# Five blocks merged into one, with the first contexts projected inside attention

## What was changed

All five stages become one block: each engine's programs of the five stages are strung together, and a semaphore wait stands where a later stage reads or overwrites what another engine leaves behind (`s_zb` ahead of the first scores, `s_yc` ahead of the first slots). SP loads contexts 0 and 1 in attention's last unit but one, each load with the waits for the stores that it needs; the wait for all stores is gone. In the last unit TensorE turns context 0 after pair 1, projects it after pair 2, and turns context 1 ahead of pair 3's values; ScalarE copies the first. The PSUM banks of mix are renamed to ones that are free by then. The last unit's context store is issued ahead of the first expert's weights, which now come between later context loads, `w1` after load 4 and `w2` after load 8; the splitting of `w1` into high and low parts moves from steps 1 to 4 of mix to steps 4 to 7. Re-indented lines are not shown.

```diff
-        def load_contexts(sp, i, par):
+        def load_contexts(sp, i):
+            par, last = i % 2, min((i * UB + UB - 1) // AB, AU - 1)
+            sp.wait_ge(s_cst[0], (last // 2 + 1) * CST + 16)
+            if last > 0:
+                sp.wait_ge(s_cst[1], (last + 1) // 2 * CST)
             src = c_d[bass.ds(i * UT, UT), :].rearrange("(u t) e -> t u e", u=2)
             sp.dma_start(cN[par][:], src).then_inc(s_c_in[par], 16)
...
 # attend, SyncE, body of a unit
                             load_v(sp, i + 1, 1 - par)
+                    if isinstance(i, int) and i == AU - 2:
+                        load_contexts(sp, 0)
+                        load_contexts(sp, 1)
                         store_contexts(sp, i - 1, 1 - par)
                     over_units(sp, body, AU)
-                    sp.wait_ge(s_cst[0], CST + 16)
-                    sp.wait_ge(s_cst[1], CST)
-                    load_contexts(sp, 0, 0)
-                    load_contexts(sp, 1, 1)
...
 # attend, ScalarE, behind a pair's exponent
+                        if isinstance(i, int) and i == AU - 1 and q == 1:
+                            mix_copy(act, 0)
...
 # attend, TensorE
+                    final = isinstance(i, int) and i == AU - 1
                         for q in range(AQ):
...
+                        if final and q == 3:
+                            mix_opening(pe, q)
                             values(i, par, q)
+                        if final and q < 3:
+                            mix_opening(pe, q)
+                pe.wait_ge(s_zb, 6)
                     scores(0, 0, 0)
...
 # mix
-            o_ps, x2T_ps, cT_ps = (bank[0], bank[4]), bank[1], bank[2]
-            g_ps = bank[3][0:TT, 0:NT * E]
-            route = (bank[7], bank[2])
+            o_ps, x2T_ps, cT_ps = (bank[0], bank[2]), bank[3], bank[1]
+            g_ps = bank[4][0:TT, 0:NT * E]
+            route = (bank[7], bank[1])
...
+            def opening(pe, q):
+                if q == 1:
+                    pe.wait_ge(s_sub, AU * AQ - 1)
+                    turn_context(pe, 0)
+                elif q == 2:
+                    project(pe, 0)
+                elif q == 3:
+                    turn_context(pe, 1)
...
 # mix, SyncE
-                    sp.dma_start(w1s[:], w1[0].rearrange("(k p) n -> p k n", p=P)).then_inc(s_w1, 16)
-                    sp.dma_start(w2s[:], w2[0].rearrange("(k p) n -> p k n", p=P)).then_inc(s_w2, 16)
-                    store_contexts(sp, AU - 1, (AU - 1) % 2)
-                    sp.wait_ge(s_cst[0], AU // 2 * CST + 16)
-                    sp.wait_ge(s_cst[1], (AU // 2 - 1) * CST)
                     for i in range(NU - 2):
-                        if i == 1:
-                            sp.wait_ge(s_cst[1], AU // 2 * CST)
                         sp.wait_ge(s_cT, i + 1)
-                        load_contexts(sp, i + 2, i % 2)
+                    load_contexts(sp, i + 2)
+                    if i == 0:
+                        store_contexts(sp, AU - 1, (AU - 1) % 2)
+                    if i == 2:
+                        sp.dma_start(w1s[:], w1[0].rearrange("(k p) n -> p k n", p=P)).then_inc(s_w1, 16)
+                    if i == 6:
+                        sp.dma_start(w2s[:], w2[0].rearrange("(k p) n -> p k n", p=P)).then_inc(s_w2, 16)
...
 # mix, GpSimd (and ScalarE alike)
-                        if 1 <= s <= 4:
-                            low_w1_first(s - 1)
+                    if 4 <= s <= 7:
+                        low_w1_first(s - 4)
...
 # mix, TensorE
-                    turn_context(0)
-                    turn_context(1)
-                    project(0, 0)
-                    project(0, 1)
-                    turn_context(2)
                     for s in range(NU):
                         if s + 1 < NU:
-                            project(s + 1, 0)
-                            project(s + 1, 1)
+                        project(pe, s + 1)
+                    if s == 0:
+                        turn_context(pe, 2)
...
 # combine, VectorE
+                dve.wait_ge(s_yc, E * 4)
                     tile_slots(0, 0)
...
+        with nc.allow_non_contiguous_dma(reason="bias columns"), nc.Block() as block:
+            @block.sync
+            def _(sp):
+                embed_sync(sp)
+                attend_sync(sp)
+                mix_sync(sp)
+                expert_sync(sp)
+                combine_sync(sp)
 # and the other engines likewise
```

More of the change, by code:

```diff
@@ L383, in body @@
[L383 to L392, removed]
-                        last.then_inc(s_hP, 1)
-                        if lag:
-                            turn_normed(i - 1)
-                        if not last_unit(i):
-                            patches(i + 1, 1 - par, uses + par)
-                        if lag:
-                            project(i - 1)
@@ L546, in build, with body @@
-        with ExitStack() as ctx:
+                        last.then_inc(s_qk, 1)
+                def body(i, par, uses):
+                    lag = not (isinstance(i, int) and i == 0)
+                    pe.wait_ge(s_pTl, (i + 1) * 3)
+                    pe.wait_ge(s_h, i)
+                    for u in range(2):
+                        for k in range(KF):
+                            for a, b in PARTS:
+                                last = nc.tensor.matmul(h_ps[0:TT, u * D:(u + 1) * D], pT[a][:, k, u * TT:(u + 1) * TT],
+                                                        wT[b][:, k, :], start=(k == 0 and (a, b) == PARTS[0]),
+                                                        stop=(k == KF - 1 and (a, b) == PARTS[-1]))
+                    last.then_inc(s_hP, 1)
+                    if lag:
+                        turn_normed(i - 1)
+                    if not last_unit(i):
+                        patches(i + 1, 1 - par, uses + par)
+                    if lag:
+                        project(i - 1)
@@ new lines, in tensor, with scalar, patches, copy_normed @@
+                patches(0, 0, 1)
+                over_units(pe, body)
+                turn_normed(NU - 1)
+                project(NU - 1)
+            def scalar(act):
+                act.wait_ge(s_wTt, 1)
+                for k in range(3):
+                    nc.scalar.activation(wT[0][:, 2 * k:2 * k + 2, :], bank[k][:].rearrange("p (k n) -> p k n", k=2),
+                                         ACT.Copy).then_inc(s_wTc, 1)
+                def patches(i):
+                    for k in range(3):
+                        act.wait_ge(s_pT, i * 3 + k + 1)
+                        for gg in range(2):
+                            src, dst = patch_block(k, gg)
+                            last = nc.scalar.activation(dst[0], src, ACT.Copy)
+                        last.then_inc(s_pTc, 1)
+                def copy_normed(j):
+                    act.wait_ge(s_x1T, j + 1)
+                    nc.scalar.activation(x1Ts[0][:], x1T_ps[:, 0:2 * UT].rearrange("p (k t) -> p k t", k=2),
+                                         ACT.Copy).then_inc(s_x1Tc, 1)
+                def queries_keys(j):
+                    act.wait_ge(s_qkst, j * 64)
+                    for n, (dst, ps, scale) in enumerate(((qs, q_ps, HD ** -0.5), (ks, k_ps, 1.0))):
+                        act.wait_ge(s_qk, j * 2 + n + 1)
+                        for h in range(KD):
+                            nc.scalar.activation(dst[:, h, :], ps[:, h * UT:(h + 1) * UT], ACT.Identity,
+                                                 bias=colb[:, n, h:h + 1], scale=scale).then_inc(s_qkc, 1)
+                def body(i, par, uses):
+                    lag = not (isinstance(i, int) and i == 0)
+                    if lag:
+                        copy_normed(i - 1)
+                    if not last_unit(i):
+                        patches(i + 1)
+                    if lag:
+                        queries_keys(i - 1)
+                patches(0)
+                act.wait_ge(s_wts, WTS * 16)
+                act.wait_ge(s_bq4, 1)
+                over_units(act, body)
+                copy_normed(NU - 1)
+                queries_keys(NU - 1)
@@ L789, in build, with mix @@
         s_st, s_stc = sem("weights_turned"), sem("weights_copied")
-        with ExitStack() as ctx:
+        def mix():
+            ctx = ExitStack()
             cT = [sb(ctx, f"cT{k}", [P, KD, UT]) for k in range(2)]
@@ new lines, in mix, with copy_context, turn_context @@
+            ctx.close()
+            def copy_context(act, i):
+                act.wait_ge(s_cT, i + 1)
+                if i >= 2:
+                    act.wait_ge(s_o, (i - 1) * 2)
+                nc.scalar.activation(cT[i % 2][:], cT_ps[:, 0:2 * UT].rearrange("p (k t) -> p k t", k=2),
+                                     ACT.Copy).then_inc(s_cTc, 1)
+            def turn_context(pe, i):
+                pe.wait_ge(s_c_in[i % 2], (i // 2 + 1) * 16)
+                pe.wait_ge(s_cTc, i)
+                for h in range(KD):
+                    for u in range(2):
```

(191 more changed lines are left out.)

1623 lines of the change are left out of this document (702 added, 921 removed).

## What the kernel has to compute

```python
h = tok(x, W, b)                                   # (64, 36, 256)
n = layernorm(h)
Q, K, V = n @ wq + bq, n @ wk + bk, n @ wv + bv    # each reshaped to (B*16, 36, 16)
ctx = softmax(Q @ K.T / 4) @ V                     # reshaped back to (64, 36, 256)
h = h + layernorm(ctx @ wo + bo + n) * gamma + beta
t = layernorm(h)
probs = softmax(t @ gate_w)                        # (64, 36, 8)
top_p, top_idx = top_k(probs.T, 9)                 # per image and expert
xin = take(t, top_idx)
y = gelu(xin @ w1) @ w2 * top_p[..., None]
h = h + zeros.at[b, top_idx].add(y)
```

## The kernel as it stood

| what | value |
|---|---|
| time, median of 3 runs | 605.12 us (603.0 to 605.64) |
| the profiled execution's own time | 603.56 us |
| its span | 601.0 us |
| mean granted clock of TensorE | 0.935 |
| PE busy | 521.9 us (87%) |
| DVE busy | 396.2 us (66%) |
| ACT busy | 252.5 us (42%) |
| POOL busy | 241.8 us (40%) |
| DMA | 52.64 MB in 138848 packets, 111544 of them under 512 B |

### Profiler output for the unedited kernel

How to read it: one execution, slowest core, us unless ns; L and a number is a source line. 1 busy time by engine, 2 the same in 40 slices (tenths; PEclk the granted TensorE clock), 3 DMA queues, 4 the chain that set the end, 5 groups by cost and what they waited for, 6 DMA issues and landing times. The chain is left out here.

```text
span 601.0 us, 12555 instructions
## 1 busy us (share of the span) xinstructions
PE 521.9 (87%) x4366; PEld 468.4 (78%) x4366; DVE 396.2 (66%) x939; ACT 252.5 (42%) x544; POOL 241.8 (40%) x213
## 2 busy tenths in 40 slices
PE   2589998996589888568888989999999999999897
PEld 2589998985246555447768779999999999999875
DVE  1678888875448667239995539487695957857343
ACT  2223444431358556205534655335263443534132
POOL 2024232235298775015423435544446554452000
PEclk9789999999779999669985979999999999999999
DMA  5507768669737776751100242223222223300054
GB/s 174 168 8 129 106 129 124 110 94 121 96 90 96 95 125 66 158 107 58 31 1 25 64 136 80 71 72 117 93 70 70 70 72 100 107 2 0 2 141 127
DMA packets 138848, 52.64 MB, mean 88 GB/s; under 512 B 111544, under 2 KB 133308, under 8 KB 138812
## 3 DMA queue, kind: packets, MB, share of 16 engines
q1 hardware_dynamic: 138812, 52.17, 41.5%
HBM read 38.01 MB, written 14.14 MB: 87 GB/s over the span
## 5 line engine op out<-in xcount | busy, mean ns | idle before, releaser
L1296 PE MATMUL bank<-xin_hi,w_hi 128*128 128x324 f32 (+1 forms) x256 | 77.4, 302 | 2.8 <-DVE xin_lo L1367 2.8
L1296 PE MATMUL bank<-xin_lo,w_hi 128*128 128x324 f32 (+1 forms) x256 | 77.9, 304 | 0.0
L1296 PE MATMUL bank<-xin_hi,w_lo 128*128 128x324 f32 (+1 forms) x256 | 77.2, 302 | 0.0
L1309 PE MATMUL bank<-hidden_hi,w_lo 128*128 128x324 f32 (+1 forms) x256 | 75.7, 296 | 0.0
L1309 PE MATMUL bank<-hidden_hi,w_hi 128*128 128x324 f32 (+1 forms) x256 | 75.7, 296 | 0.0
L1309 PE MATMUL bank<-hidden_lo,w_hi 128*128 128x324 f32 (+1 forms) x256 | 75.5, 295 | 0.0
L225 POOL TENSOR_TENSOR Kbd<-mk,Kc 128x1152 f32<-128x1152 f32 x32 | 67.8, 2149 | 18.1 <-ACT Kc L665 15.6
L1351 POOL TENSOR_TENSOR w_lo<-w2s,w_hi 128x256 fp32r<-128x256 f32 x64 | 54.4, 858 | 50.0 <-ACT w_hi L1331 49.3
L1386 DVE TENSOR_TENSOR hidden_lo<-hidden,hidden_hi 128x252 fp32r<-128x252 f32 (+1 forms) x128 | 73.7, 576 | 0.0
L1335 ACT ACTIVATE hidden<-bank 128x252 f32<-128x252 f32 (+1 forms) x128 | 52.7, 411 | 45.6 <-DVE hidden_lo L1386 28.2
L1345 POOL TENSOR_TENSOR w_lo<-w1s,w_hi 128x512 fp32r<-128x512 f32 x28 | 45.0, 1637 | 48.1 <-ACT w_hi L1322 48.1
(11 more groups left out here) (152 smaller groups left out, 1268.3 us busy)
## 6 DMA issues: line engine op xcount, KB each, us to landing
w1s<-in_L_ffn_w SPq DMA_DIRECT2D x8, 1024.0 KB, 4.9
w2s<-in_L_ffn_w SPq DMA_DIRECT2D x8, 1024.0 KB, 5.4
xraw<-in_x SPq DMA_DIRECT2D x30, 216.0 KB
v_scratch<-vs SPq DMA_DIRECT2D x11, 216.0 KB
q_scratch<-qs SPq DMA_DIRECT2D x22, 108.0 KB, 4.7
k_scratch<-ks SPq DMA_DIRECT2D x22, 108.0 KB, 6.4
cN<-c_scratch SPq DMA_DIRECT2D x11, 216.0 KB
qst<-q_scratch SPq DMA_DIRECT2D x8, 288.0 KB, 4.4
```

Of the source, the lines that this page charges most:

```text
L1296: last = nc.tensor.matmul(bank[i % 4][:, 0:HS[n]], w1p[a][:, k, m * P:(m + 1) * P], xp[b][:, k, OFF[n]:OFF[n] + HS[n]], start=(k == 0 and ...
L1309: last = nc.tensor.matmul(bank[4 + 2 * n + f][:, 0:HS[n]], w2p[a][:, m, f * P:(f + 1) * P], hp[b][:, m, OFF[n]:OFF[n] + HS[n]], start=(m = ...
```

## Forecast, written ahead of the run

Unchanged chains pace each stage, so the gain was sought at the handovers, where every engine waits for the slowest: 4 + 11 + 3 = 18 us, and 605.12 - 18 = 587 us, range 580 to 594.

## On the chip

New time over old: 0.9711, so faster.

The kernel now takes 587.16 us (median of 4, 584.87 to 587.33) where the kernel before took 604.06 us beside it: a ratio of 0.9711, with a 95% interval of 0.9673 to 0.975, or 16.9 us less by the medians. The profiled execution took 587.33 us, with a span of 585.4 us against 601.0.

The account below looks back on a forecast made before the run.

Parts of the forecast that it names:

- Embed to attend, 4 us: Handover from embed to attention: scores began 5.5 us after the cleared banks were done; 4 us counted as gain.
- Attend to mix, 11 us: Main term, handover from attention to mix: unit 1 measured 13.7 us earlier, less a late context load; 11 us counted.
- The TensorE work in the last pairs: End of attention: projecting unit 0 there puts TensorE work ahead of the last values, estimated at 4 us.
- Unit 2's or 3's contexts may come some 2 to 3 us late: Start of mix: a context load behind the last store lands late, by some 2 to 3 us.
- Mix to experts, 3 us: Handover from mix to experts: 2.76 us of TensorE idle time goes, 3 us with a little clock.
- The last handover, nil: Handover from experts to combine, the last between stages: priced at no gain.
- The other side, 610 us: Slower case: both weight loads hold contexts up 9.30 us each, inserted TensorE work costs 4 us; slower by over 0.5%: 0.03.

## Afterwards

### Why the total came out right, and two of its terms did not

The prediction was 587 us, from three terms: 4 us for the handover from embed to attend, 11 us from attend to mix, 3 us from mix to the experts. Measured: 587.16 us. That the total holds is luck: the second term came out some 7 us short, the third about 4 us over, and what is left is within what two executions of one kernel differ by. In what follows, a context load is the DMA that fetches the attention output of one of mix's units, and a unit is measured when VectorE begins to take its mean and variance.

**The main cause.** The gain of 16.9 us has two parts of about the same size. One is the order of the transfers: with the last context store ahead of the first expert's weights as the only change to the kernel before (the weights and their splitting come later), it took 595.68 us in place of 603.44 (7.8 us). The other is the one block: with the rest of the change kept and five blocks put back, the kernel took 594.26 us, 7.1 us over the kernel after. That is 14.9 of the 16.9 us by the medians; the 2 us left are within the noise, as the interval of the whole ratio (0.9673 to 0.975) alone is 4.7 us wide. Everything but the one block gains no more than the order alone does (ratios of 0.9849 and 0.9847), so the early context loads and the early projection bring nothing on balance. The traces of these two kernels show why: from attention's unit 6 (its first context product) to the measurement of mix's unit 2 it takes 34.7 us with the early loads and the projection and 32.2 with the order alone, and a shorter stretch at half clock behind it gives that back.

**Embed to attend, 4 us: right.** Scores began 5.5 us after the last thing that they need, the cleared banks, and 4 of these were to be gained. The wait is 0.05 us in all four traces with one block, and 5.3 to 5.7 in the four with five. From the clearing of the banks to attention's unit 6 it takes 82.0 to 84.1 us in the one group and 86.3 to 89.4 in the other: 4.4 us between the means.

**Attend to mix, 11 us: the step that failed.** The prediction let unit 0 be measured 4 us after the old end of attention, unit 1 a pace later, and took off some 2.7 us for a late context load. From attention's unit 6 to the measurement of unit 2 it took 39.6 us in both traces of the kernel before and 35.5 after the change: a gain of 4.2 us, not 11. Three costs make up the difference:

- The early loads of contexts 0 and 1 stand ahead of a context store for which attention's last unit waits. From unit 6's first context product to unit 7's it took 10.1 to 10.4 us in the three traces without early loads, and 12.1 to 13.1 in the five with them: 2 to 3 us (3.0 in the kernel after) that the prediction put at nothing. That the loads do it is argued from these traces; no run moved them alone.
- The TensorE work in the last pairs (turning the first contexts and projecting unit 0), put at 4 us, cost 7.99 - 3.38 = 4.6 us between unit 7's first and last context product, 0.6 more. The size was about right; but it also sent the last store out later, and the prediction saw only what it did to unit 0.
- "Unit 2's or 3's contexts may come some 2 to 3 us late": unit 2 came 10.25 us after unit 1 where the pace is 4.26, 6.0 us late and 3.3 more than priced. VectorE idled 5.90 us ahead of it, because context load 3 was issued behind the last store.

Both of the last two were taken away in a run. With the store one load further back, unit 6 to unit 2 took 29.5 us, 10.1 less than before and near the 11 that were forecast, and the kernel took 579.38 us. Without the mix work in the pairs it took 29.7 us there, and the kernel 581.28 us, 5.9 less by the medians, though the intervals overlap.

The wait for load 3 arose mostly in SyncE's program: its buffer was free at 250.68, but SyncE waited for the last context product, spent 2.76 us issuing the store, and issued the load at 255.03. That is 4.35 of the 5.90 us. The Trainium skill states in "DMA: Bandwidth & Descriptors", section "Queues, rings and completion order", that each DMA engine takes descriptors from a ring in order. The traces agree as far as they go: the load behind the store landed late and the one ahead of it did not, but only the other 1.55 us of the wait can be the queue. With the weights ahead of the store again, the store's issue took 7.04 us in place of 2.76, and unit 6 to unit 2 took 40.2 us in place of 35.5.

**Mix to experts, 3 us: too small.** This term was 2.76 us of idle TensorE and a little clock. From unit 10's measurement to the first expert matmul the stretch shrank from 39.68 to 32.76 us, by 6.9. Putting the five blocks back returns 2.7 of it, which is the waiting point that was priced. The other 4.2 us go with TensorE's clock: in the kernel before it was granted half its clock from 312.4 to 332.9, 18 us of them in this stretch; after the change from 303.9 to 314.1, 6.5 us of them in it, while the matmuls of the stretch and their order are the same. The traces do not say why the clock comes back sooner. In the profiled execution of the kernel before, the first 6 us of the experts were at half clock too, and from their first matmul to the end of the span it took 246.6 us against 245.0 after the change. But in the second trace of the kernel before they start at full clock and take 243.7 us, so this 1.5 us belongs to the execution and not to the change.

**The last handover, nil: right.** The idle time ahead of the first copy was 0.33 us and is gone.

In the two spans unit 2 came 6.8 us earlier where 15 were forecast (4.3 and 4.2, less 1.6 by which embed ended later), and the rest gave 8.8 where 3 were: 15.6 us in place of 18. Against the second trace of the kernel before, unit 2 came 11.6 us earlier and the rest gave 6.3.

**The other side, 610 us,** needed both weight loads to hold the contexts up. They did not: `w1` was issued at 257.90, behind load 4, and from unit 2 on the units follow at 4.25 to 4.26 us, VectorE's pace, to unit 5, then at 5.13 while `w1` is split.

### What to carry to other kernels

Here a load waited for the store that SyncE had to issue ahead of it, and a store was held in its issue behind 2 MB of weights: order the queue by when each landing is needed, and look at the next load behind each large store, not only at the first. Moving the last store behind one more load was worth about as much here (7.8 us) as merging all blocks (7.1 us). Work that is put into the gaps of a dependent chain delays what hangs on the end of that chain, so price it there: here it brought the first unit forward by 1.3 us and cost 4.7 us at the third. And when a total comes out right, check its terms against the events of the trace, and against a second trace of the same kernel: this one was right with one term 7 us short and another 4 us over.

### What the runs showed of the hardware that was not expected

TensorE's clock can stay at half for long with the engine busy. With the order of the transfers as the only change to the kernel before, the windows ahead of the experts were these (us, PE busy, instructions, granted clock, DMA share, GB/s):

```profile
312.00:316.00 4.00, 4.00 (x16) 0.50 0.00 0
316.00:320.00 4.00, 3.79 (x17) 0.50 0.15 47
320.00:324.00 4.00, 4.00 (x18) 0.50 0.14 42
324.00:328.00 4.00, 4.00 (x19) 0.68 0.01 5
```

The engine was busy 4.00, 3.79 and 4.00 us of three windows at 0.50, and the clock came back only in the next. The length of this half-clock stretch fell into two groups, three traces at some 20.5 us (two of the kernel before, one with the order alone) and five at some 10.2, with nothing between. TensorE ran the same matmuls in the same order, and had been less busy just before the clock fell: 1.32 of the last 4 us in each of the three, 1.9 to 2.8 in the five. The two go together in these eight traces; no run shows the one to be the cause of the other. The five have the early context loads and the renamed PSUM banks in common, the three have neither, and these were not separated. It was worth about 4 us.

Executions of one kernel differ in the clock as well: of the two traces of the kernel before, one starts the experts with 6 us at half and the other at full. With the order alone the profiled execution took 597.03 us at a mean granted clock of 0.934, the shortest 592.32 us at 0.954; whether the half-clock stretch makes that difference was not seen, as only the first has a trace.
